# Three steps of quantising a batch's rows: from GpSimd to VectorE

**Trace summary.** One profiled execution on the slowest core, in us unless ns is written; L12 is line 12 of the kernel. 1 busy time (PEld: TensorE's weight loads), 2 busy tenths in 40 slices (PEclk: granted clock), 3 DMA queues, 4 the chain that ended last, 5 costly groups with the idle time before them and its releaser, 6 DMA issues.

```text
span 396.6 us, 5796 instructions
## 1 busy us (share of the span) xinstructions
PE 340.1 (86%) x2037; PEld 266.0 (67%) x2037; DVE 219.5 (55%) x441; ACT 209.9 (53%) x340; POOL 280.5 (71%) x225
## 2 busy tenths in 40 slices
PE   2499798799989485394999898989999999999995
PEld 1377566466657274373887686868888888888883
DVE  4778566355785556715645754734445544445433
ACT  1347576688777776405545434644545545354331
POOL 4453749978789795972695977749968877887730
PEclk9999999789988777577899999999999999999999
DMA  6500000180000000004664456427753666546101
GB/s 224 170 0 2 1 2 3 37 206 2 5 2 4 2 2 0 0 2 144 171 170 129 132 139 198 129 72 205 196 161 106 165 169 198 148 145 189 52 0 53
DMA packets 53052, 37.05 MB, mean 93 GB/s; under 512 B 36024, under 2 KB 46688, under 8 KB 53024
## 3 DMA queue, kind: packets, MB, share of 16 engines
q1 hardware_dynamic: 52528, 35.93, 32.0%
q10 hardware_dynamic: 496, 0.76, 0.6%
HBM read 35.36 MB, written 1.18 MB: 92 GB/s over the span
## 4 chain that ended last, share of the span: by engine, by line
PE 67%; POOL 11%; DVE 8%; ACT 8%; issue 3%; DMA 2%; SPq 0%; POOLq 0%; DVEq 0%; ACTq 0%
PE ps L455 52%; POOL ptl L678 3%; PE ps L954 2%; DMA wraw<-in_L_attn_Wk 2%; ACT pt L791 2%; PE ps L975 2%; PE ps L1126 2%; DVE hl L554 2%; PE ps L904 2%; PE ps L958 1%; PE ps L978 1%; POOL vr L319 1%; PE ps L905 1%; POOL gl L352 1%; DVE zf L1183 1%
## 5 line engine op out<-in xcount | busy, mean ns | idle before, releaser
L352 POOL TENSOR_TENSOR gl<-wstage,gh 128x768 fp32r<-128x768 f32 x48 | 88.7, 1852 | 20.4 <-ACT gh L439 20.4
L365 POOL TENSOR_TENSOR tg<-sg,wb 128x512 f32<-128x512 f32 x48 | 70.2, 1462 | 27.1 <-ACT sg L425 25.3
L455 PE MATMUL ps<-zth,gh 128*128 128x512 f32 x192 | 77.5, 403 | 0.7 <-ACT sg L425 0.7
L554 DVE TENSOR_TENSOR hl<-hf,hh 128x512 fp32r<-128x512 f32 x48 | 53.1, 1105 | 42.4 <-ACT hh L429 42.4
L455 PE MATMUL ps<-ztl,gh 128*128 128x512 f32 x192 | 76.1, 397 | 0.0
L455 PE MATMUL ps<-zth,gl 128*128 128x512 f32 x192 | 76.0, 396 | 0.0
L429 ACT ACTIVATE hh<-hf 128x512 fp32r<-128x512 f32 x48 | 30.2, 630 | 70.9 <-DVE hf L550 70.9
L550 DVE TENSOR_TENSOR hf<-ps,tg 128x512 f32<-128x512 f32 x48 | 33.2, 691 | 57.2 <-POOL tg L365 55.8
L678 POOL TENSOR_TENSOR ptl<-pt,pth 128x768 f16<-128x768 f32 x32 | 52.8, 1652 | 10.1 <-ACT pth L797 9.8
L439 ACT ACTIVATE gh<-wstage 128x768 fp32r<-128x768 f32 x48 | 39.9, 839 | 20.8 <-PE ps L455 12.5
L455 PEld LDWEIGHTS ps<-zth,gh 128*128 128x128 f32 x192 | 37.0, 193 | 8.8 <-ACT sg L425 1.1
(11 more groups left out here) (153 smaller groups left out, 631.3 us busy)
## 6 DMA issues: line engine op xcount, KB each, us to landing
wstage<-in_L_ffn_w_gate SPq DMA_DIRECT2D x32, 192.0 KB, 3.7
wstage<-in_L_ffn_w_up SPq DMA_DIRECT2D x32, 192.0 KB, 4.3
wstage<-in_L_ffn_w_down SPq DMA_DIRECT2D x16, 384.0 KB, 5.0
wb<-routing_t SPq DMA_DIRECT2D x32, 192.0 KB, 3.0
wb<-routing_t SPq DMA_DIRECT2D x32, 128.0 KB, 2.9
wb<-routing_t SPq DMA_DIRECT2D x32, 64.0 KB, 2.8
xs<-in_x SPq DMA_DIRECT2D x4, 256.0 KB, 6.4
cw<-in_ctx SPq DMA_DIRECT2D x1, 1024.0 KB, 5.6
```

The costliest lines, as they stand in the source:

```text
L352: pool.tensor_tensor(gl[:, r % 2, part], wstage[:, r % 2, part], gh[:, r % 2, part].bitcast(F32), ALU.subtract).then_inc(g["glo"], 1)
L365: pool.tensor_tensor(tg[:, q % 2], sg[:, q % 2], wb[:, r % 2, c], ALU.mult).then_inc(g["tmul"], 1)
L455: mm = pe.matmul(dst, a, b, start=first and k == 0 and j == 0, stop=last and k == n - 1 and j == 2, skip_group_check=True)
L554: dve.tensor_tensor(hl[:, q % 3], hf[:, q % 2], hh[:, q % 3].bitcast(F32), ALU.subtract).then_inc(g["hlo"], 1)
```

**Old kernel.**

| what | value |
|---|---|
| median of 3 runs | 399.28 us (398.36 to 400.81) |
| the profiled execution's own time | 398.41 us |
| its span in the profile | 396.6 us |
| TensorE (PE) busy | 340.1 us, 86% |
| GpSimd (POOL) busy | 280.5 us, 71% |
| VectorE (DVE) busy | 219.5 us, 55% |
| ScalarE (ACT) busy | 209.9 us, 53% |
| mean granted TensorE clock | 0.934 |
| chain of waits, by engine | PE 67%, POOL 11%, DVE 8%, ACT 8%, issue 3%, DMA 2% |

**Computes.**

```python
x = x + _L0_attn_ref(_layernorm(x, axis=-1), ...)
x = x + _L0_xattn_ref(_layernorm(x, axis=-1), ctx_2048)
x = x + _L0_ffn_ref(_layernorm(x, axis=-1), ...)
...
def quant_dequant_act_1x128(x):
    E, M, K = x.shape
    xb = x.reshape(E, M, K // BLK, BLK)
    amax = jnp.max(jnp.abs(xb), axis=-1, keepdims=True)
    safe = jnp.maximum(amax, ACT_EPS)
    q = (xb * (FP8_MAX / safe)).astype(jnp.float8_e4m3fn)
    return (q.astype(jnp.float32) * (safe / FP8_MAX)).reshape(E, M, K)
...
xq = quant_dequant_act_1x128(x)
wq = quant_dequant_weight_128x128(weight)
return jnp.einsum('emk,enk->emn', xq, wq)
```

**Change tried.** VectorE scales a batch's rows right after it has their scale, and adds and takes off the magic number right after it has formed it. GpSimd keeps only the small product of the two scales (xsc). Each operation keeps its operands, its size and its semaphore.

```diff
                 b = rows_of(step, "scales")
                 if b is not None:
-                    if b == 0:
-                        pool.wait_ge(g["pj"], 8)
                     pool.wait_ge(g["qsc"], b + 1)
-                    pool.tensor_tensor(xq1[:, b % 2], row_blocks(b),
-                                       xam[:, b, 4, :].unsqueeze(2).to_broadcast([P, 4, P]), ALU.mult
-                                       ).then_inc(g["qs1"], 1)
                     pool.tensor_tensor(
                         xsc[:, b].rearrange("p (t k) n -> p t k n", k=KT),
...
-                b = rows_of(step, "round")
-                if b is not None:
-                    o = b % 2
-                    pool.wait_ge(g["qs3"], b + 1)
-                    pool.tensor_tensor(xq3[:, o], xq1[:, o], xq2[:, o], ALU.add).then_inc(g["qs4"], 1)
-                    pool.wait_ge(g["qs4"], b + 1)
-                    pool.tensor_tensor(xqb[:, o], xq3[:, o], xq2[:, o], ALU.subtract).then_inc(g["qsb"], 1)
...
                 xa = xam[:, b]
                 quant_scales(dve, xa, ACT_FLOOR, "qam", "qsf", "qsc", b + 1)
+                if b == 0:
+                    dve.wait_ge(g["pj"], 8)
+                dve.tensor_tensor(xq1[:, b % 2], row_blocks(b), xa[:, 4, :].unsqueeze(2).to_broadcast([P, 4, P]),
+                                  ALU.mult).then_inc(g["qs1"], 1)
 
             def round_rows(b):
 
                 dve.wait_ge(g["qs1"], b + 1)
-                round_step(dve, xq1[:, b % 2], xq2[:, b % 2], "qs2", "qs3", b + 1)
+                o = b % 2
+                round_step(dve, xq1[:, o], xq2[:, o], "qs2", "qs3", b + 1)
+                dve.wait_ge(g["qs3"], b + 1)
+                dve.tensor_tensor(xq3[:, o], xq1[:, o], xq2[:, o], ALU.add).then_inc(g["qs4"], 1)
+                dve.wait_ge(g["qs4"], b + 1)
+                dve.tensor_tensor(xqb[:, o], xq3[:, o], xq2[:, o], ALU.subtract).then_inc(g["qsb"], 1)
```

**Forecast.** TensorE was taken to bound the feed-forward turns, the four-engine chain the attention stage ahead. Terms -2 - 0.3 + 0.7 = -1.6 us, rounded to 1.8 for load off GpSimd, gave 397.5 us, range 393.5 to 402.5 us.

**After the run.** Slower: a run takes 1.3% more time than it did.

The kernel after takes 404.82 us (median of 4 runs, 404.41 to 405.47), the one before beside it 400.0 us: ratio 1.0127, 95% interval 1.0087 to 1.0167. The change makes the kernel slower by 4.8 us. The profiled span went from 396.6 to 402.4 us.

The account below looks back on a forecast made before the run.

Parts of the forecast that it names:

- The third batch: Attention stage: scaling swapped from GpSimd to VectorE, 0.99 for 0.69 us, a gain of 0.3 us; rounding off the chain.
- The price of a moved operation: On VectorE, a 128x512 operation with both operands in SBUF was taken to cost 0.69 us when nothing disturbed it.
- The fourth batch: In the feed-forward turns, VectorE waited 3.44 us for GpSimd before one product, so its longer list fits; effect 0.
- The second batch: GpSimd's chain loses 3.52 us, scaling on VectorE returns 0.69 us; about 2 us of the remaining 2.8 us counted.
- The first batch: VectorE's row maxima wait behind the new work, a loss of about 0.7 us for one operation.
- The way to slower: First two batches' three new VectorE operations each 1.1 us longer beside GpSimd: 6.6 us added, near 404 us; slower chance 0.18.

**Why the prediction was wrong.**

The forecast was 397.5 us, a gain of about 1.8 us; measured were 404.82 us against 400.0 us, a loss of 4.8 us. Slower by over 1% had been given a chance of 0.18.

The main cause: VectorE works through its list in order, and the third batch's rounding stands in that list ahead of ztl, the low part of the second batch's rows, on which TensorE's routing logits wait. Before, VectorE's part of that rounding took 2.39 us and ztl ended 0.34 us ahead of the logits' start; there was no more slack than that. After, the rounding took 5.56 us, ztl came 3.34 us late and TensorE stood idle for 3.57 us. Changing the third batch alone took 403.42 us (ratio 1.0114, 1.0077 to 1.0152). Leaving all work on VectorE and only moving that rounding behind ztl took 400.59 us (1.0046, 1.002 to 1.0072).

Point by point:

- **The third batch: "its rounding is off the chain", a gain of 0.3 us.** This is the step that failed. The chain before passes through GpSimd's splits gl and its division at this place, and not through the rounding; the forecast took "not on the chain" for "free". The distance to the chain was 0.34 us: that is how long the reader of what stands behind the rounding in VectorE's list could have waited. The 0.3 us for the scaling were near: from the batch's block maxima to the start of its rounding 6.08 us passed before and 5.87 us after.
- **The price of a moved operation, 0.69 us.** It nearly holds: in the first three batches the moved ones took 0.69 to 0.78 us each in the kernel after. But the rounding now began 0.88 us sooner, beside a split, and the bit mask ahead of the moved ones, the first step of forming the magic number, took 2.00 us instead of 0.43 us, the small routing weight wrt behind them 1.27 instead of 0.23 us. With the splits held back until the rounding was done, the rounding took 2.49 instead of 5.56 us and the kernel 402.47 us (1.0077, 1.0047 to 1.0106). With the third batch's adding and taking off back on GpSimd the mask still took 2.00 us, and the kernel 404.35 us (1.014, 1.011 to 1.0171); that this regained nothing in the time stays open. So the moved operations' own time, 1.54 us, is less than half of the 3.34 us.
- **The fourth batch: "its longer list fits; 0".** Mis-sized: changed alone it took 400.7 us, a ratio of 1.0029 (1.0003 to 1.0054), about 1.2 us. The 3.44 us that VectorE had waited for GpSimd belong to the product one turn later than the one that now stands behind the rounding; that one came 7.02 us after the product ahead of it, where before it was 4.42 us. The wait did take up that delay: the next product was on time again. What it did not cover is that ScalarE and GpSimd were held up meanwhile, so that a split of GpSimd's fell beside three operations of the following turn (hl, wun, wrt), which took 1.79 us longer in the kernel after.
- **The second batch: about 2 us gained, less the scaling on VectorE.** GpSimd was relieved of 3.5 us there and the chain left it, but from the second batch's block maxima to the third's the time is the same, 22.19 us before (133.00 to 155.19) and 22.17 us after (132.35 to 154.52). In four other kernels with this batch changed it was 21.71 to 21.87 us, so at most 0.5 us came of the 2 us. The chain after runs through TensorE's products for the next pairs instead: another path lay close beside GpSimd's.
- **The first batch: 0.7 us lost.** Not seen in the kernel after, where the distance from the first to the second batch's block maxima was 20.57 us against 21.03 us before. But the four other kernels with this batch changed took 21.56 to 21.61 us, and the two with it unchanged 20.86 and 21.03 us, so a loss of about 0.6 us, near the forecast, is likely; the second batch's small gain takes most of it back.
- **The way to slower** was named with the right mechanism, waits of VectorE beside GpSimd. It was put on the three new operations of the first two batches; the waits came in the third and the fourth, and in operations that had been VectorE's all along. That its 404 us lies near the measured time is luck.

With the third batch's rounding moved behind ztl and the fourth batch's adding and taking off back on GpSimd, the kernel took 399.21 us, 0.9993 of before (0.9975 to 1.0011). What is left of the loss lies within that interval.

**What to carry to other kernels.**

When work moves to an engine that works through its list in order, read that engine's list behind the place where it lands, and for each later operation the slack of its reader; a chain of waits shows only the one path that ended last, and here another lay 0.34 us beside it. An operation's price is that of its new place and neighbours: the same rounding took 2.49, 5.56 or 7.86 us on VectorE, and the longest of the three cost nothing because nobody waited. If a move loses, try its place in the order before the engine: one line of order returned most of this loss.

**What the runs showed of the hardware.**

**A VectorE operation can wait out nearly a whole GpSimd one.** The bit mask over 128x512 elements took 0.43 us or less alone and 2.00 us when it began 0.10 us after a split of 1.88 us; even wrt, 128x64 elements, went from 0.23 to 1.27 us. With the splits held back, the mask and the operation behind it took 0.41 and 0.51 us. Each operation of a list can wait anew: where the third batch's rounding ran wholly beside splits, its four operations took 1.45, 1.92, 2.19 and 2.20 us. But ztl, which takes one of its two inputs from PSUM, kept its 0.68 us beside a split. GpSimd waits as well: its two divisions at 164.02 us took 1.39 us beside the moved operations, and 0.73 to 0.77 us where VectorE left them alone. The Trainium skill, "SBUF — State Buffer", section "Who interferes with whom", says that VectorE in a 2-port mode, or with two SBUF inputs beside a GpSimd operation that reads SBUF, shares a port pair with GpSimd as an exclusive lock, so that the second to issue blocks until the first is done. The trace agrees: the rest of the split and the mask's own time in a row would be 1.88 - 0.10 + 0.43 = 2.21 us, and 2.00 us were measured.

**TensorE's clock rose later in the kernel after, which the idle time alone does not explain.** In both kernels the granted clock from 156 to 170 us was 0.50, the lower of its two levels (1.2 of 2.4 GHz). The hidden layer's products behind the logits start 0.43 us apart at that level and 0.23 us apart after it rose. The first twelve of them took 4.48 us to the transposes behind them before (170.34 to 174.82) and 5.10 us after (173.61 to 178.71), behind 3.57 us of idle time. The idle time alone does not decide this: with the third batch alone changed TensorE idled the same 3.57 us and the twelve took 4.26 us, and with the rounding moved behind ztl it did not idle there and they took 4.95 us. So 0.6 of the 4.2 us by which the first silu was late came with a later rise of the clock, and what set its moment stays open.
